# Code stores move to ScalarE's DMA queue, and the rank products alternate between two pairs of PSUM banks

## The chip, the cores and the metric

The kernel runs on one core of a Trainium2 chip. The metric is the device time of the whole kernel in microseconds, as the median of several runs. Before the change it is 1278.4 us, the median of 3 runs (1272.95 to 1280.36).

## The reference

Two graph layers over one dense 8192 x 8192 matrix `adj`, of which about 0.2% is nonzero, with 64 features a node.

```python
def layer0(features, adj, W):
    deg = jnp.sum(adj, axis=1, keepdims=True)
    neigh = adj @ features / (deg + 1.0)
    return jnp.concatenate([features, neigh], axis=-1) @ W.T

def layer1(inp, adj, weight, bias):
    support = inp @ weight
    mask = (adj != 0).astype(support.dtype)
    rank = jnp.cumsum(mask, axis=1)          # which nonzero of its row this is
    deg = rank[:, -1:]
    k = jnp.minimum(deg, 100.0)
    pos = rank - (deg - k)
    w = mask * jnp.where(pos > 0, 0.5 ** (k - pos), 0.0)
    return w @ support + bias

h = jnp.maximum(_layernorm(x), 0.0)
x = x + layer0(h, adj, L0_gnn_W)
h = jnp.maximum(_layernorm(x), 0.0)
x = x + layer1(h, adj, L1_gnn_weight, L1_gnn_bias)
```

## The kernel before

`adj` is read once, transposed and reversed, in 8 strips of 1024 nodes and 16 groups a strip; a group is 4 tiles of 128 x 1024 float32, 2 MB, and four groups fit into the buffer `adj`. For each group VectorE and ScalarE make the 0/1 mask, VectorE adds up the row sums, and TensorE makes three products: `l0` (layer 0), `tot` (running totals of the mask, for the next group) and `rank` (the rank of each nonzero within its group, plus the counts of all groups before). The counts come from `tot` by way of ScalarE's copy `before` and a small DMA from SP's queue, which puts them into row 0 of the group's mask; the first rank matmul of the group waits for that DMA. ScalarE's relu turns each half tile of rank (512 columns, one PSUM bank, two banks in turn) into a weight code. In 74 of the 128 groups the codes are stored to memory as bytes by SP's queue and read again in a last phase, from about 1100 us on, for the layer 1 product; in the other 54, at the ends of strips 1 to 7 ("direct" groups), the product is made at once in the PSUM tensor `part`. ScalarE's queue issues the 2 MB loads, one at the end of each group.

Of the kernel before, what the change touches and what calls it, by code (L numbers as in the profile page):

```python
# [22 lines left out]
ACT = mybir.ActivationFunctionType  # L23
# [42 lines left out]
def build_program(nc, x_t, adj_t, rows_t, w_t, weight, bias, out_t):  # L66
# [25 lines left out]
    def own(s):  # L92

        return slice(tiles - TILES * (s + 1), tiles - TILES * s)

    def place(tau):
        t = tau % TILES
        return tau - t + t % (TILES // 2) * 2 + t // (TILES // 2)
# [4 lines left out]
    with ExitStack() as ctx:  # L103
# [52 lines left out]
        pe_sums = w_direct[:].rearrange("p a c -> p (a c)").bitcast(F32)[:, 0:CHUNK]  # L156


        rank_ps = [psum("rank_a"), psum("rank_b")]
        l0_ps = psum("l0")  # L160
        tot_ps = psum("tot")
        part_ps = ctx.enter_context(nc.psum_tensor("part", [P, STRIP], F32))
# [111 lines left out]
        @block.sync  # L274
        def _(sp):
            def load(n):
                sp.dma_start(adj[:, n % SLOTS, :], adj_groups[n]).then_inc(adj_in[n % SLOTS], 16)

            def load_x(q):
                t0, t1 = pieces[q]  # L280
                sp.dma_start(x_all[:, t0:t1, :], x_t[:, t0:t1, :]).then_inc(x_in[q], 16)

            load_x(0)
            load_x(1)
            load_x(2)
            load(0)
            load_x(3)
            load(1)
            load_x(4)
            load(2)  # L290
            load(3)

            sp.wait_ge(consts, 2)
            for half in range(2):
                rows = halves[half]
                sp.dma_start(w1[rows, half, :], w_t[0:F, :]).then_inc(par_in, 16)
                sp.dma_start(w2[rows, half, :], w_t[F:2 * F, :]).then_inc(par_in, 16)
                sp.dma_start(wn[rows, half, :], weight).then_inc(par_in, 16)
                sp.dma_start(bias_col[rows, :], bias.unsqueeze(1)).then_inc(par_in, 16)

            def put_before(n):

                sp.wait_ge(before_ready, n + 1)
                for c in range(2):
                    row = F * c + n % groups * GROUP
                    sp.dma_start(mask[0:1, n % RING, :, chunks[c]], before[row:row + GROUP, n % RING, :]  # L306
                                 ).then_inc(before_in[n % RING], 16)

            def store(n):

                m = stored_index(n)
                sp.wait_ge(relu_done, 2 * GROUP * (n + 1))
                sp.dma_start(codes[m], code[:, m % RING].rearrange("p k i -> p (k i)")).then_inc(code_out[m % RING], 16)

            def first_supports(e):

                sp.wait_ge(lo_done, e + 1)
                for half in range(2):
                    row = own(e).start + half * (TILES // 2)
                    rows = support[0:1, own(e), :].rearrange("p (t half) f -> p half t f", half=2)[:, half]  # L320
                    for c in range(2):
                        sp.dma_start(support_v[F * c + row:F * c + row + TILES // 2, c, :], rows).then_inc(support_v_in, 16)

            put_before(0)
            for n in range(total):
                s, g = divmod(n, groups)
                if n + 1 < total:
                    put_before(n + 1)
                if s and g == SUPPORTS_AT:
                    first_supports(s - 1)  # L330
                if g == groups // 2:
                    if s:
                        sp.wait_ge(rank_v_ready, s)
                    sp.dma_start(adj_v[:], rows_t[s]).then_inc(adj_v_in, 16)
                if not is_direct(n):
                    store(n)


            for q in range(RING):
                sp.wait_ge(code_out[q], 16 * len(range(q, stored_total, RING)))  # L340
            for m, (s, g) in enumerate(code_groups):
                slot = m % CODE_SLOTS
                if m == 1:
                    sp.wait_ge(deg_ready, strips)
                elif 2 <= m < 7:
                    last = total - SLOTS + (0, 1, 2, 2, 3)[m - 2]
                    sp.wait_ge(mask_ready, last + 1)
                    sp.wait_ge(zeros_ready, last + 1)
                    sp.wait_ge(deg_added, last + 1 - PE_SUMS)
                    sp.wait_ge(l0_done, last + 1)  # L350
                elif 7 <= m < CODE_SLOTS:
                    sp.wait_ge(rank_done, 2 * tiles * strips)
                elif m >= CODE_SLOTS:
                    old = m - CODE_SLOTS
                    if by_dve[old]:
                        sp.wait_ge(dec_dve, decoded(by_dve, old))
                    if by_act[old]:
                        sp.wait_ge(dec_act, decoded(by_act, old))
                if m == groups - 2:

                    first_supports(strips - 1)
                sp.dma_start(code_rooms[slot][0], codes[stored_before[s] + g]).then_inc(code_in[slot], 16)

            last = strips - 1
            sp.wait_ge(y_ready, strips)
            sp.dma_start(out_t[:, last * TILES:, :], t_a[:] if last % 2 == 0 else t_c[:]).then_inc(last_done, 16)
            sp.wait_ge(last_done, 16)
# [3 lines left out]
        def _(pool):  # L371
# [50 lines left out]
            pool.wait_ge(wmax_part, 1)  # L422
            nc.gpsimd.partition_all_reduce(wm[:, 3:4], wm[:, 2:3], P, RMAX).then_inc(wmax_all, 1)

            for s in range(strips - 1):
                pool.wait_ge(y_ready, s + 1)
                pool.dma_start(out_t[:, s * TILES:(s + 1) * TILES, :], t_a[:] if s % 2 == 0 else t_c[:]
                               ).then_inc(out_done[s % 2], 16)
# [5 lines left out]
        def _(pe):  # L434
# [13 lines left out]
                ins.then_inc(totals_done, 1)  # L448

            def rank(n, k, c):  # L450
                step = 2 * (GROUP * n + k) + c
                if k == 0 and c == 0:
                    pe.wait_ge(before_in[n % RING], 32 * (n // RING + 1))
                if step >= 2:

                    pe.wait_ge(relu_done, step - 1)
                matrix = here_z if k == OWN_TILE else here
                for rows in halves:
                    ins = nc.tensor.matmul(rank_ps[c][rows, :], matrix[:, rows], mask[:, n % RING, k, chunks[c]], start=True,  # L459
                                           stop=True, skip_group_check=True)  # L460
                ins.then_inc(rank_done, 1)

# [23 lines left out]
            def direct(t):  # L486
# [4 lines left out]

                    pe.wait_ge(part_ready, s - 1)
                for c in range(2):
                    pe.wait_ge(relu_done, 2 * t + c + 1)
                    for rows in halves:
                        ins = nc.tensor.matmul(part_ps[rows, chunks[c]], support[:, place(tau), rows], w_direct[:, t % 2, chunks[c]],  # L496
                                               start=opening, stop=True, skip_group_check=True)
# [119 lines left out]
                direct(t)  # L617


            o_ps = [[rank_ps[0][:], rank_ps[1][:]], [part_ps[:, 0:CHUNK], part_ps[:, CHUNK:STRIP]]]  # L620

            e_last = strips - 1
            end_late = {4: [end_h1t], 6: [end_support, end_own]}
# [6 lines left out]
                    ins = nc.tensor.matmul(e1_ps[halves[c], :], merge[:], feat_o[c][:], start=True, stop=True)  # L630
                ins.then_inc(fin_ps, 1)

            pe.wait_ge(relu_done, 2 * tiles * strips)
            end_agg(e_last)
            for m, (s, g) in enumerate(code_groups):
                nth = m - code_start[s]
# [42 lines left out]
        def _(act):  # L679
# [26 lines left out]
                act.dma_start(adj[:, n % SLOTS, :], adj_groups[n]).then_inc(adj_in[n % SLOTS], 16)  # L706

            def relu(n, k, c):
                step = 2 * (GROUP * n + k) + c
                act.wait_ge(rank_done, step + 1)  # L710
                if is_direct(n):
                    bias = rank_bias[:, 1:2] if k == OWN_TILE else 0.0
                    nc.scalar.activation(w_direct[:, k % 2, chunks[c]].bitcast(I16), rank_ps[c][:], ACT.Relu, bias=bias,  # L713
                                         scale=CODE_UNIT).then_inc(relu_done, 1)
                else:
                    bias = rank_bias[:, 0:1] if k == OWN_TILE else 0.0
                    nc.scalar.activation(code[:, stored_index(n) % RING, k, chunks[c]], rank_ps[c][:], ACT.Relu, bias=bias  # L717
                                         ).then_inc(relu_done, 1)

            def rank_v_copy(s):  # L720
                act.wait_ge(rank_v_ready, s + 1)
# [67 lines left out]
            for n in range(total):  # L789
# [10 lines left out]
                for k in range(GROUP):  # L800
# [6 lines left out]
                    if k == 0 and n + 2 < total:  # L807
                        find_zeros(n + 2)
                    relu(n, k, 1)
                    if (k, 1) == fetch_at:  # L810
                        fetch_before(n + 1)
                    if s == 0 and (n, k) in squares_at:
# [22 lines left out]
            def sums_out(s):  # L835
                act.wait_ge(l1_done, products_done(stored_before[s + 1]))
                if s:

                    act.wait_ge(fin_ps, s)
                nc.scalar.activation(feat_o[0][:], rank_ps[0][:] if s % 2 == 0 else part_ps[:, 0:CHUNK], ACT.Copy  # L840
                                     ).then_inc(o_act, 1)

            for m, (s, g) in enumerate(code_groups):
# [18 lines left out]
        def _(dve):  # L862
# [213 lines left out]
            def sums_out(s):  # L1076
                dve.wait_ge(l1_done, products_done(stored_before[s + 1]))
                if s:

                    dve.wait_ge(fin_ps, s)  # L1080
                nc.vector.tensor_copy(feat_o[1], rank_ps[1][:] if s % 2 == 0 else part_ps[:, CHUNK:STRIP]).then_inc(o_dve, 1)

            def result(s):

# [57 lines left out]
```

## Times and profile before

| | |
|---|---|
| median of 3 runs | 1278.4 us |
| the profiled execution: time, span | 1276.77 us, 1275.0 us |
| granted TensorE clock | 0.989 |
| busy: PE, DVE, ACT | 1148.6, 980.4, 938.5 us |
| DMA moved | 354.70 MB, mean 278 GB/s |
| relu of 128 x 512 into `code` (L717), each | 0.60 us |
| ScalarE's mask over 128 x 1024 (L695), each | 1.05 us |
| issue of a store or a load (L313, L706) | 0.33 us |
| rank matmuls of two groups, from first to first (352.06 to 367.57 us) | 15.5 us |

Busy time is the time in which an engine executes; the profile also tells what released an engine that had been waiting. PE is TensorE's matmuls and PEld its weight loads; ACT is ScalarE, DVE VectorE, POOL GpSimd. SPq and ACTq are the instructions by which an engine issues a DMA. A name such as L459 is a line of the kernel. `rank_a` and `rank_b` are the two PSUM banks of the rank product.

### The profile page before, as it was taken

Reading aid. Unit: us, or ns where it says so; the run is one execution under the profiler, and the core shown is the slowest. Engines: PE = TensorE matmul, PEld = TensorE weight load, DVE = VectorE, ACT = ScalarE, POOL = GpSimd, SP = SyncE. Lnnn points to the kernel's source line nnn. Section 1 sums busy time; section 2 is a strip of 40 time slices with the busy share of each in tenths; the row PEclk is TensorE's granted clock in tenths of the full one; section 3 lists DMA queues with packets and bytes.
Section 4 is the critical chain, followed back from the end, with each engine's and each line's share of the span. In section 5 each row is a group of like instructions: output and inputs, shape, how many; then the busy total and the mean of one; then the engine's idle time right before and its main releaser. Section 6 shows DMA issues by size and latency. Waiting matters only on the chain.

```text
span 1275.0 us, 18427 instructions
## 1 busy us (share of the span) xinstructions
PE 1148.6 (90%) x7165; PEld 473.0 (37%) x7165; DVE 980.4 (77%) x556; ACT 938.5 (74%) x1440; POOL 16.1 (1%) x48
## 2 busy tenths in 40 slices
PE   2988888888888988899899989998999899989998
PEld 0422333333323432343234334443444344434443
DVE  6387788877878797769677887788777977688685
ACT  2677767777777777777777777777777778658774
POOL 2000000000000000000000000000000000000000
PEclk9999999999999999999999999999999999989999
DMA  8498978996899679867877688668776777349872
GB/s 332 166 323 324 321 290 321 340 331 230 313 339 342 253 264 338 321 250 274 315 281 263 249 302 296 257 241 304 270 265 255 272 288 278 142 159 367 288 274 89
DMA packets 45350, 354.70 MB, mean 278 GB/s; under 512 B 6672, under 2 KB 7696, under 8 KB 28880
## 3 DMA queue, kind: packets, MB, share of 16 engines
q10 hardware_dynamic: 17856, 260.05, 56.3%
q1 hardware_dynamic: 26848, 91.64, 18.6%
q0 software_dynamic: 560, 1.84, 0.5%
q8 instruction: 57, 0.93, 0.3%
q14 instruction: 29, 0.24, 0.1%
HBM read 311.53 MB, written 40.89 MB: 276 GB/s over the span
## 4 chain that ended last, share of the span: by engine, by line
PE 61%; DMA 22%; ACT 9%; issue 3%; DVE 2%; SPq 2%; POOL 1%; DVEq 0%; ACTq 0%; POOLq 0%
PE l L481 21%; DMA mask<-before 19%; PE rank_a L459 7%; PE part L496 7%; PE tot L445 6%; PE rank_b L459 6%; PE part L653 4%; ACT code L717 3%; DMA adj<-adj_t 3%; PE rank_a L653 2%; PE rank_b L653 2%; ACT before L686 2%; ACT mask L695 2%; SPq L306 2%; PE e L517 1%
## 5 line engine op out<-in xcount | busy, mean ns | idle before, releaser
L481 PE MATMUL l<-adj,h_all 128*64 128x512 f32 x2048 | 531.4, 598 | 0.0
L970 DVE TENSOR_TENSOR deg_acc<-deg_acc,adj 128x4096 f32<-128x4096 f32 x117 | 517.0, 4419 | 0.0
L956 DVE TENSOR_SCALAR mask<-adj 128x3072 bf16<-128x3072 f32 x128 | 225.0, 1758 | 174.4 <-DMA adj<-adj_t 125.7
L459 PE MATMUL rank_a<-mask,here 128*64 128x512 bf16 x768 | 152.6, 393 | 77.3 <-DMA mask<-before 72.0
L717 ACT ACTIVATE code<-rank_a 128x512 uint8<-128x512 f32 x222 | 132.4, 596 | 62.4 <-PE rank_a L459 62.2
L481 PEld LDWEIGHTS l<-adj,h_all 128*64 128x64 f32 x2048 | 145.9, 138 | 73.7 <-issue 10.5
L717 ACT ACTIVATE code<-rank_b 128x512 uint8<-128x512 f32 x222 | 132.5, 597 | 36.1 <-PE rank_b L459 35.1
L459 PE MATMUL rank_b<-mask,here 128*64 128x512 bf16 x768 | 151.1, 389 | 8.3 <-ACT code L717 6.6
L695 ACT ACTIVATE mask<-adj 128x1024 bf16<-128x1024 f32 x128 | 134.9, 1054 | 6.4 <-DMA adj<-adj_t 6.4
L496 PE MATMUL part<-w_direct,support 128*64 128x512 bf16 x864 | 129.9, 380 | 0.1
L686 ACT ACTIVATE before<-tot,before_bias 128x512 bf16<-128x512 f32 x128 | 87.9, 687 | 51.8 <-PE tot L445 50.2
L713 ACT ACTIVATE w_direct<-rank_b 128x512 int16<-128x512 f32 x162 | 96.6, 597 | 27.2 <-PE rank_b L459 26.4
L713 ACT ACTIVATE w_direct<-rank_a 128x512 int16<-128x512 f32 x162 | 96.8, 598 | 25.3 <-PE rank_a L459 20.3
L459 PEld LDWEIGHTS rank_b<-mask,here 128*64 128x64 bf16 x768 | 44.1, 110 | 181.1 <-ACT code L717 83.5
L459 PEld LDWEIGHTS rank_a<-mask,here 128*64 128x64 bf16 x768 | 43.3, 108 | 181.5 <-DMA mask<-before 99.0
L445 PE MATMUL tot<-mask,later 128*64 128x512 bf16 x768 | 105.9, 383 | 0.7 <-DVE mask L956 0.7
L496 PEld LDWEIGHTS part<-w_direct,support 128*64 128x64 f16 x864 | 49.6, 110 | 75.0 <-issue 32.1
L717 ACT ACTIVATE code<-rank_b,rank_bias 128x512 uint8<-128x512 f32 x74 | 50.8, 687 | 13.3 <-PE rank_b L459 7.7
L445 PEld LDWEIGHTS tot<-mask,later 128*64 128x64 bf16 x768 | 43.4, 111 | 44.1 <-issue 6.6
L459 PE MATMUL rank_a<-mask,here_z 128*64 128x512 bf16 x256 | 49.8, 385 | 10.7 <-ACT code L717 10.7
L1100 DVE TENSOR_SCALAR adj<-adj 128x2560 int16<-128x2560 uint8 (+1 forms) x38 | 56.8, 1547 | 1.3 <-DMA adj<-codes 1.3
L851 ACT ACTIVATE adj<-adj 128x1536 int16<-128x1536 uint8 (+1 forms) x37 | 56.4, 1587 | 1.1 <-DMA adj<-codes 1.1
(170 smaller groups left out, 1010.1 us busy)
## 6 DMA issues: line engine op xcount, KB each, us to landing
adj<-adj_t ACTq DMA_DIRECT2D x124, 2048.0 KB, 8.7
codes<-code SPq DMA_DIRECT2D x74, 512.0 KB, 8.9
adj<-codes SPq DMA_DIRECT2D x40, 512.0 KB, 5.2
adj<-adj_t SPq DMA_DIRECT2D x4, 2048.0 KB, 17.5
mask<-codes SPq DMA_DIRECT2D x16, 512.0 KB, 5.5
code<-codes SPq DMA_DIRECT2D x9, 512.0 KB, 5.3
deg_acc<-codes SPq DMA_DIRECT2D x9, 512.0 KB, 5.2
mask<-before SPq DMA_DIRECT2D x256, 4.0 KB
```

Source lines behind the costliest of these rows:

```text
L445: ins = nc.tensor.matmul(tot_ps[halves[c], :], matrix[:, tiles - 1 - tau:2 * tiles - 1 - tau], mask[:, n % RING, k, chunks[c]], start=tau ...
L459: ins = nc.tensor.matmul(rank_ps[c][rows, :], matrix[:, rows], mask[:, n % RING, k, chunks[c]], start=True, stop=True, skip_group_check=True)
L481: ins = nc.tensor.matmul(l0_ps[halves[c], :], h_all[:, place(tau), :], adj[:, n % SLOTS, cols], start=tau == 0, stop=True, skip_group_chec ...
L496: ins = nc.tensor.matmul(part_ps[rows, chunks[c]], support[:, place(tau), rows], w_direct[:, t % 2, chunks[c]], start=opening, stop=True, ...
L653: ins = nc.tensor.matmul(o_ps[s % 2][c], support[:, place(g * GROUP + k), :], w[:, k * STRIP + c * CHUNK:k * STRIP + (c + 1) * CHUNK], sta ...
L686: nc.scalar.activation(before[:, n % RING, :], tot_ps[:], ACT.Identity, bias=before_bias[:, 0:1]).then_inc(before_ready, 1)
L695: nc.scalar.activation(mask[:, n % RING, OWN_TILE, :], adj[:, n % SLOTS, OWN_TILE * STRIP:], ACT.Abs_reciprocal_sqrt, scale=ZERO_SCALE, bi ...
L713: nc.scalar.activation(w_direct[:, k % 2, chunks[c]].bitcast(I16), rank_ps[c][:], ACT.Relu, bias=bias, scale=CODE_UNIT).then_inc(relu_done, 1)
L717: nc.scalar.activation(code[:, stored_index(n) % RING, k, chunks[c]], rank_ps[c][:], ACT.Relu, bias=bias).then_inc(relu_done, 1)
L956: nc.vector.tensor_scalar(mask[:, n % RING, 0:OWN_TILE, :].rearrange("p k i -> p (k i)"), adj[:, n % SLOTS, 0:OWN_TILE * STRIP], 0.0, None ...
L970: nc.vector.tensor_tensor(deg_acc[:], deg_acc[:], adj[:, n % SLOTS, :], ALU.add).then_inc(deg_added, 1)
L1100: nc.vector.tensor_scalar(code_rooms[slot][1][:, cols], code_rooms[slot][0][:, cols], CODE_UNIT, None, ALU.mult).then_inc(dec_dve, 1)
```

## The change

- The stores of the codes are issued by ScalarE, after the first tile of the following group, into the queue that also has the loads. SP's queue keeps the counts (and small transfers); the load of `adj_v` goes to GpSimd's queue, behind its reduction of the weights, and the parameter loads are issued after the counts of group 2.
- The two rank banks become one tensor `rank` of 1024 columns. In groups that are neither direct nor the first of a strip, the tiles take turns between `rank` and `part`, and one relu of 1024 columns follows each tile. In all other groups relus stay at 512 columns, on `rank` alone.
- The counts of `relu_done` that other engines wait for follow from that.

```diff
@@ -92,6 +92,24 @@
     def own(s):
 
         return slice(tiles - TILES * (s + 1), tiles - TILES * s)
+
+    def whole_relu(n):
+
+        return n % groups > 0 and not is_direct(n)
+
+    def relus(n, k, c):
+
+        past = sum(GROUP if whole_relu(i) else 2 * GROUP for i in range(n))
+        return past + (k + 1 if whole_relu(n) else 2 * k + c + 1)
+
+    def last_in_bank(n, k, c):
+
+        t = GROUP * n + k
+        in_turn = whole_relu(n)
+        for old in reversed(range(max(t - 2, 0), t)):
+            if (old % 2 if whole_relu(old // GROUP) else 0) == (k % 2 if in_turn else 0):
+                return old // GROUP, old % GROUP, c
+        return None
 
     def place(tau):
         t = tau % TILES
@@ -156,7 +174,7 @@
         pe_sums = w_direct[:].rearrange("p a c -> p (a c)").bitcast(F32)[:, 0:CHUNK]
 
 
-        rank_ps = [psum("rank_a"), psum("rank_b")]
+        rank_ps = ctx.enter_context(nc.psum_tensor("rank", [P, STRIP], F32))
         l0_ps = psum("l0")
         tot_ps = psum("tot")
         part_ps = ctx.enter_context(nc.psum_tensor("part", [P, STRIP], F32))
@@ -290,14 +308,6 @@
             load(2)
             load(3)
 
-            sp.wait_ge(consts, 2)
-            for half in range(2):
-                rows = halves[half]
-                sp.dma_start(w1[rows, half, :], w_t[0:F, :]).then_inc(par_in, 16)
-                sp.dma_start(w2[rows, half, :], w_t[F:2 * F, :]).then_inc(par_in, 16)
-                sp.dma_start(wn[rows, half, :], weight).then_inc(par_in, 16)
-                sp.dma_start(bias_col[rows, :], bias.unsqueeze(1)).then_inc(par_in, 16)
-
             def put_before(n):
 
                 sp.wait_ge(before_ready, n + 1)
@@ -306,11 +316,14 @@
                     sp.dma_start(mask[0:1, n % RING, :, chunks[c]], before[row:row + GROUP, n % RING, :]
                                  ).then_inc(before_in[n % RING], 16)
 
-            def store(n):
-
-                m = stored_index(n)
-                sp.wait_ge(relu_done, 2 * GROUP * (n + 1))
-                sp.dma_start(codes[m], code[:, m % RING].rearrange("p k i -> p (k i)")).then_inc(code_out[m % RING], 16)
+            def load_parameters():
+                sp.wait_ge(consts, 2)
+                for half in range(2):
+                    rows = halves[half]
+                    sp.dma_start(w1[rows, half, :], w_t[0:F, :]).then_inc(par_in, 16)
+                    sp.dma_start(w2[rows, half, :], w_t[F:2 * F, :]).then_inc(par_in, 16)
+                    sp.dma_start(wn[rows, half, :], weight).then_inc(par_in, 16)
+                    sp.dma_start(bias_col[rows, :], bias.unsqueeze(1)).then_inc(par_in, 16)
 
             def first_supports(e):
 
@@ -328,12 +341,8 @@
                     put_before(n + 1)
                 if s and g == SUPPORTS_AT:
                     first_supports(s - 1)
-                if g == groups // 2:
-                    if s:
-                        sp.wait_ge(rank_v_ready, s)
-                    sp.dma_start(adj_v[:], rows_t[s]).then_inc(adj_v_in, 16)
-                if not is_direct(n):
-                    store(n)
+                if n == 1:
+                    load_parameters()
 
 
             for q in range(RING):
@@ -422,6 +431,10 @@
             pool.wait_ge(wmax_part, 1)
             nc.gpsimd.partition_all_reduce(wm[:, 3:4], wm[:, 2:3], P, RMAX).then_inc(wmax_all, 1)
 
+            for s in range(strips):
+                if s:
+                    pool.wait_ge(rank_v_ready, s)
+                pool.dma_start(adj_v[:], rows_t[s]).then_inc(adj_v_in, 16)
             for s in range(strips - 1):
                 pool.wait_ge(y_ready, s + 1)
                 pool.dma_start(out_t[:, s * TILES:(s + 1) * TILES, :], t_a[:] if s % 2 == 0 else t_c[:]
@@ -448,15 +461,16 @@
                 ins.then_inc(totals_done, 1)
 
             def rank(n, k, c):
-                step = 2 * (GROUP * n + k) + c
                 if k == 0 and c == 0:
                     pe.wait_ge(before_in[n % RING], 32 * (n // RING + 1))
-                if step >= 2:
-
-                    pe.wait_ge(relu_done, step - 1)
+                if last_in_bank(n, k, c):
+                    pe.wait_ge(relu_done, relus(*last_in_bank(n, k, c)))
+                if whole_relu(n) and k == 1 and n // groups > 1:
+                    pe.wait_ge(part_ready, n // groups - 1)
+                bank = part_ps if whole_relu(n) and k % 2 else rank_ps
                 matrix = here_z if k == OWN_TILE else here
                 for rows in halves:
-                    ins = nc.tensor.matmul(rank_ps[c][rows, :], matrix[:, rows], mask[:, n % RING, k, chunks[c]], start=True,
+                    ins = nc.tensor.matmul(bank[rows, chunks[c]], matrix[:, rows], mask[:, n % RING, k, chunks[c]], start=True,
                                            stop=True, skip_group_check=True)
                 ins.then_inc(rank_done, 1)
 
@@ -491,7 +505,8 @@
 
                     pe.wait_ge(part_ready, s - 1)
                 for c in range(2):
-                    pe.wait_ge(relu_done, 2 * t + c + 1)
+                    n = s * groups + tau // GROUP
+                    pe.wait_ge(relu_done, relus(n, tau % GROUP, c))
                     for rows in halves:
                         ins = nc.tensor.matmul(part_ps[rows, chunks[c]], support[:, place(tau), rows], w_direct[:, t % 2, chunks[c]],
                                                start=opening, stop=True, skip_group_check=True)
@@ -617,7 +632,7 @@
                 direct(t)
 
 
-            o_ps = [[rank_ps[0][:], rank_ps[1][:]], [part_ps[:, 0:CHUNK], part_ps[:, CHUNK:STRIP]]]
+            o_ps = [[rank_ps[:, 0:CHUNK], rank_ps[:, CHUNK:STRIP]], [part_ps[:, 0:CHUNK], part_ps[:, CHUNK:STRIP]]]
 
             e_last = strips - 1
             end_late = {4: [end_h1t], 6: [end_support, end_own]}
@@ -630,7 +645,7 @@
                     ins = nc.tensor.matmul(e1_ps[halves[c], :], merge[:], feat_o[c][:], start=True, stop=True)
                 ins.then_inc(fin_ps, 1)
 
-            pe.wait_ge(relu_done, 2 * tiles * strips)
+            pe.wait_ge(relu_done, relus(total - 1, GROUP - 1, 1))
             end_agg(e_last)
             for m, (s, g) in enumerate(code_groups):
                 nth = m - code_start[s]
@@ -706,16 +721,27 @@
                 act.dma_start(adj[:, n % SLOTS, :], adj_groups[n]).then_inc(adj_in[n % SLOTS], 16)
 
             def relu(n, k, c):
-                step = 2 * (GROUP * n + k) + c
-                act.wait_ge(rank_done, step + 1)
+
+                whole = whole_relu(n)
+                if whole and c == 0:
+                    return
+                cols = slice(0, STRIP) if whole else chunks[c]
+                act.wait_ge(rank_done, 2 * (GROUP * n + k) + c + 1)
                 if is_direct(n):
                     bias = rank_bias[:, 1:2] if k == OWN_TILE else 0.0
-                    nc.scalar.activation(w_direct[:, k % 2, chunks[c]].bitcast(I16), rank_ps[c][:], ACT.Relu, bias=bias,
+                    nc.scalar.activation(w_direct[:, k % 2, cols].bitcast(I16), rank_ps[:, cols], ACT.Relu, bias=bias,
                                          scale=CODE_UNIT).then_inc(relu_done, 1)
                 else:
                     bias = rank_bias[:, 0:1] if k == OWN_TILE else 0.0
-                    nc.scalar.activation(code[:, stored_index(n) % RING, k, chunks[c]], rank_ps[c][:], ACT.Relu, bias=bias
+                    bank = part_ps if whole and k % 2 else rank_ps
+                    nc.scalar.activation(code[:, stored_index(n) % RING, k, cols], bank[:, cols], ACT.Relu, bias=bias
                                          ).then_inc(relu_done, 1)
+
+            def store(n):
+
+                m = stored_index(n)
+                act.wait_ge(relu_done, relus(n, GROUP - 1, 1))
+                act.dma_start(codes[m], code[:, m % RING].rearrange("p k i -> p (k i)")).then_inc(code_out[m % RING], 16)
 
             def rank_v_copy(s):
                 act.wait_ge(rank_v_ready, s + 1)
@@ -807,6 +833,8 @@
                     if k == 0 and n + 2 < total:
                         find_zeros(n + 2)
                     relu(n, k, 1)
+                    if k == 0 and n and not is_direct(n - 1):
+                        store(n - 1)
                     if (k, 1) == fetch_at:
                         fetch_before(n + 1)
                     if s == 0 and (n, k) in squares_at:
@@ -837,7 +865,7 @@
                 if s:
 
                     act.wait_ge(fin_ps, s)
-                nc.scalar.activation(feat_o[0][:], rank_ps[0][:] if s % 2 == 0 else part_ps[:, 0:CHUNK], ACT.Copy
+                nc.scalar.activation(feat_o[0][:], rank_ps[:, 0:CHUNK] if s % 2 == 0 else part_ps[:, 0:CHUNK], ACT.Copy
                                      ).then_inc(o_act, 1)
 
             for m, (s, g) in enumerate(code_groups):
@@ -1078,7 +1106,7 @@
                 if s:
 
                     dve.wait_ge(fin_ps, s)
-                nc.vector.tensor_copy(feat_o[1], rank_ps[1][:] if s % 2 == 0 else part_ps[:, CHUNK:STRIP]).then_inc(o_dve, 1)
+                nc.vector.tensor_copy(feat_o[1], rank_ps[:, CHUNK:STRIP] if s % 2 == 0 else part_ps[:, CHUNK:STRIP]).then_inc(o_dve, 1)
 
             def result(s):
 
```

## Rows read from the trace of the kernel before

**Rows 1.** Chain of waits, 340 to 410 us: start us, us, what.

```profile
356.83 0.86 PE l L481 x4
357.69 0.22 PE rank_b L459 x2
357.90 0.88 PE tot L445 x8
...
358.81 0.69 ACT before L686
...
360.14 7.38 DMA mask<-before
```

**Rows 2.** Waits, 40 to 1040 us: total us, times, longest us.

```profile
PE rank_a L459 <- DMA mask<-before: 65.5, 47, 2.4
```

**Rows 3.** Stretches of time, one with all codes stored, one mostly direct.

```profile
210.00:270.00 60.00, 50.80 (x310) 17.78 (x310) 46.76 (x15) 47.13 (x78) 0.00 (x0) 1.00 0.92 352
...
930.00:990.00 60.00, 59.19 (x422) 26.47 (x420) 45.67 (x28) 45.83 (x75) 0.00 (x0) 1.00 0.68 247
```

The columns of rows 3 are the stretch and its length in us, busy us (instructions) of PE, PEld, DVE, ACT and POOL, the granted clock, the busy share of the DMA engines and GB/s.

## The prediction

> Where the change acts, in the groups whose codes are stored, the bound is a latency and not an engine. The counts that a group's first rank matmul needs leave SP's queue just behind a store of 512 KB and take 7.38 us to land; with 0.88 us for the totals and 0.69 us for their copy before it, and the issue between, that chain is some 9.6 us long, while PE has only one group and the next totals to hide it behind [rows 1]. PE's own work in such a group is four times (0.86 + 0.22 + 0.22) plus 0.88, or 6.1 us [rows 1]; a pair of groups around this place takes 15.5 us, 7.75 each. Over the strips PE's matmuls wait 65.5 us for these counts [rows 2].
>
> The change takes the store from in front of the counts, so most of these 65 us go. Not all of it is won: in the first strips the DMA engines are already 0.92 busy at 352 GB/s [rows 3], so a group of 2.62 MB can't go below about 6.9 us. I estimate 7.15 us where it was 7.75, over 74 stored groups 44 us. Groups with direct products are bound by PE, 59.19 of 60 us busy [rows 3], and keep their time. The two pairs of banks and the relu over 1024 columns give PE and ACT slack (two relus of 0.60 us become one of about 1.05 us), worth little by themselves once DMA is the bound, perhaps 3 us. Against it I set 4 us: the store now waits behind a 2 MB load in ACT's queue, its issue costs ACT 0.33 us a group, a whole relu starts only after the second rank, and the row load behind the GpSimd reduction may hold VectorE once. The last phase is untouched. Sum: 1278 - 44 - 3 + 4 = 1235 us.
>
> The strongest way to the other side: loads and stores in one queue run one after another, the stores land so late that ScalarE waits for its code buffers, and the loads behind them come late too; half a microsecond in each of 128 groups, less a partial gain from the counts, gives about 1295 us.
>
> I predict 1235 us, between 1212 and 1262, with chances of 0.88 for faster by over 0.5%, 0.07 for within 0.5%, and 0.05 for slower by over 0.5%.

## The result and the profile after

The kernel takes 1240.4 us after the change (median of 4 runs, 1237.2 to 1244.0), against 1279.4 us before (4 runs, 1273.0 to 1280.4). The ratio is 0.971, with a 95% interval of 0.969 to 0.974: 39 us less where 43 were forecast. The profiled execution took 1237.2 us, with a span of 1235.5 us and a granted clock of 0.994 (0.989 before).

The page after, its head, its DMA queues, and the rank product, the wide relus and the two kinds of store and load; columns as in the table of engines and in the view of groups (busy us, mean ns of one, idle us before it and what ended most of it):

```profile
PE 1127.2 (91%) x7165; PEld 473.2 (38%) x7165; DVE 979.7 (79%) x556; ACT 906.3 (73%) x1176; POOL 22.6 (2%) x56
...
q10 hardware_dynamic: 28512, 298.86, 66.1%
q1 hardware_dynamic: 15040, 50.74, 11.0%
...
L473 PE MATMUL rank<-mask,here 128*64 128x512 bf16 x1272 | 246.5, 387 | 66.4 <-DMA mask<-before 48.5
...
L737 ACT ACTIVATE code<-part 128x1024 uint8<-128x1024 f32 x66 | 67.5, 1023 | 12.8 <-PE part L473 11.8
...
adj<-adj_t ACTq DMA_DIRECT2D x124, 2048.0 KB, 8.8
codes<-code ACTq DMA_DIRECT2D x74, 512.0 KB, 7.6
```

The stores have moved to q10, ScalarE's queue, and land in 7.6 us. A relu over 1024 columns takes 1.02 us. PE's matmuls still wait 48.5 us for the counts over the whole kernel, 72.0 us before.

The chain of waits after, 340 to 410 us (its window begins a little earlier), against [rows 1]:

```profile
334.40 6.30 DMA mask<-before
...
346.43 10.21 DMA adj<-adj_t
...
357.90 7.10 DMA mask<-before
...
374.48 5.88 DMA mask<-before
```

In [rows 1] the turn of the chain has the counts' DMA in it with 7.38 us. Now that DMA takes 5.9 to 7.1 us, and one turn goes through a 2 MB load instead. The waits after, 40 to 1000 us, against [rows 2] (total us, times, longest):

```profile
DVE mask L984 <- DMA adj<-adj_t: 104.0, 53, 3.9
...
PE rank L473 <- DMA mask<-before: 44.0, 46, 3.0
...
ACT mask L710 <- issue: 34.9, 28, 3.0
...
PE rank L473 <- ACT code L737: 18.1, 31, 1.4
```

The matmuls' wait for the counts went from 65.5 to 44.0 us. It did not go away. (The windows end 40 us apart, as the kernels do.) The stretch with all codes stored, against [rows 3]:

```profile
210.00:270.00 60.00, 51.82 (x332) 19.64 (x331) 49.69 (x17) 46.33 (x51) 0.00 (x0) 1.00 0.95 353
```

PE makes 332 matmuls there instead of 310, and the DMA engines are 0.95 busy instead of 0.92. (The second stretch of rows 3 isn't comparable, as the kernel is in another strip by then.)

### The profile page after: what moved, and what is told of

Same layout as the page of the kernel before. It is cut to its first block, busy times and chain, and to the rows that moved or that the text cites. A ratio compares the mean times of both kernels' runs of the same rounds, so it can differ in the third digit from the quotient of the medians.

```text
span 1235.5 us, 18163 instructions
## 1 busy us (share of the span) xinstructions
PE 1127.2 (91%) x7165; PEld 473.2 (38%) x7165; DVE 979.7 (79%) x556; ACT 906.3 (73%) x1176; POOL 22.6 (2%) x56
## 4 chain that ended last, share of the span: by engine, by line
PE 62%; DMA 24%; ACT 6%; issue 4%; DVE 2%; SPq 1%; POOL 0%; ACTq 0%; DVEq 0%; POOLq 0%
PE l L495 22%; DMA mask<-before 13%; DMA adj<-adj_t 11%; PE rank L473 11%; PE part L511 7%; PE rank L668 5%; PE tot L458 5%; PE part L668 4%; ACT code L737 3%; PE part L473 2%; PE e L532 1%; ACT before L701 1%; SPq L316 1%; PE e L557 1%; DVE adj L1128 1%
## 5 line engine op out<-in xcount | busy, mean ns | idle before, releaser
L473 PE MATMUL rank<-mask,here 128*64 128x512 bf16 x1272 | 246.5, 387 | 66.4 <-DMA mask<-before 48.5
L732 ACT ACTIVATE w_direct<-rank 128x512 int16<-128x512 f32 x324 | 187.4, 598 | 45.4 <-PE rank L473 39.5
L737 ACT ACTIVATE code<-rank 128x1024 uint8<-128x1024 f32 (+1 forms) x180 | 162.4, 908 | 49.3 <-PE rank L473 48.7
L473 PEld LDWEIGHTS rank<-mask,here 128*64 128x64 bf16 x1272 | 72.0, 109 | 276.9 <-DMA mask<-before 75.6
L732 ACT ACTIVATE w_direct<-rank,rank_bias 128x512 int16<-128x512 f32 x108 | 74.2, 687 | 37.7 <-PE rank L473 32.4
L737 ACT ACTIVATE code<-part,rank_bias 128x1024 uint8<-128x1024 f32 x66 | 73.6, 1115 | 32.0 <-PE part L473 32.0
L737 ACT ACTIVATE code<-part 128x1024 uint8<-128x1024 f32 x66 | 67.5, 1023 | 12.8 <-PE part L473 11.8
L473 PE MATMUL rank<-mask,here_z 128*64 128x512 bf16 x248 | 47.8, 382 | 5.8 <-ACT code L737 5.7
L473 PE MATMUL part<-mask,here 128*64 128x512 bf16 x264 | 51.1, 382 | 0.0
L473 PE MATMUL part<-mask,here_z 128*64 128x512 bf16 x264 | 50.9, 381 | 0.0
```

The lines of the kernel that those rows point to most:

```text
L473: ins = nc.tensor.matmul(bank[rows, chunks[c]], matrix[:, rows], mask[:, n % RING, k, chunks[c]], start=True, stop=True, skip_group_check= ...
L732: nc.scalar.activation(w_direct[:, k % 2, cols].bitcast(I16), rank_ps[:, cols], ACT.Relu, bias=bias, scale=CODE_UNIT).then_inc(relu_done, 1)
L737: nc.scalar.activation(code[:, stored_index(n) % RING, k, cols], bank[:, cols], ACT.Relu, bias=bias).then_inc(relu_done, 1)
```

## Why the counts come when they do: a reading of both traces

This is one turn of the chain before the change; its rows at 357.90, 358.81 and 360.14 us (totals, copy, the next counts' DMA) stand in [rows 1]. The piece is start us, us, what:

```profile
344.56 7.46 DMA mask<-before
352.01 0.04 issue
352.06 0.43 PE rank_a L459 x2
...
358.79 0.02 issue
...
359.52 0.58 SPq L306
360.10 0.04 issue
```

The counts of a group land, PE works through the whole group (352.06 to 357.90, 5.84 us), and only then makes the totals from which the counts of the group after the next come. The loop therefore closes over two groups: 7.4 for the DMA, 5.8 for the group, 0.9 for the totals, 1.3 for copy and issue, with the gaps 15.5 us for two groups. In this stretch every second group waits for its counts and the other hardly does. It is not so everywhere: of the 63 stored groups past the start of the kernel that are not the first of their strip, 36 wait for their counts.

The same small DMA (two transfers of 4 KB) takes far less when no load is under way. The first of these pieces is from the start of the kernel before, when no load was under way, the second from a stored group a few microseconds later:

```profile
51.16 1.68 DMA mask<-before
...
72.35 9.07 DMA mask<-before
```

Over the same 63 stored groups, the time from the issue of the counts to the start of their last packet of data has a median of 7.2 us before and 6.1 us after; for the direct groups, where no store was about, it is 5.3 us in both. At the start of the kernel, with no load under way, it is 2.0 us. So about 1 of these 7 us goes with the store's place ahead of the counts. Another 0.8 us separates stored from direct groups; there are stores in the one and not in the other, and the DMA engines are busier (0.92 and 0.68 in [rows 3]), and the traces don't separate the two. Some 3 us go with the 2 MB loads, which the change leaves alone, and 2 are the transfer by itself. The Trainium skill, "DMA: Bandwidth & Descriptors", section "Queues, rings and completion order", says that each DMA engine goes round between the queues that have work, a packet at a time. The traces fit that: a queue of its own takes the counts out from behind the store (7.2 to 6.1 us), but not out from among the packets of the other queue. They don't single it out, as the third experiment below reaches 6.2 us with the store still in the queue of the counts.

## The experiments

Three runs take the change apart, and three test what the first three left open. All times are medians, with the kernel before run beside them on the same chip: 1275.8 us for the first three, 1275.5 us for the others.

### 1. The queues alone: 1250.5 us

The kernel before with only the queue part of the change. Two places of it, the first in SP's program and the second in ScalarE's:

```diff
-                if not is_direct(n):
-                    store(n)
 ...
                     relu(n, k, 1)
+                    if k == 0 and n and not is_direct(n - 1):
+                        store(n - 1)
```

with `adj_v` by GpSimd's queue and the parameter loads behind the counts of group 2, as in the diff of the change.

Expected: 

> The kernel before with the queue part of the change alone: stores from ScalarE's queue, adj_v by GpSimd's, parameter loads after the counts of group 2; rank banks and relus as before. Theory A (the loop over two stored groups sets their pace: 7.4 us for the counts to land, about 2.3 us ahead of it for totals, copy and issue, and 5.8 us of PE work from the first rank to the next totals, 15.5 us together): counts land about 1 us sooner, each stored group is 0.5 us shorter, 1245 to 1253 us in all. Rival B (the gain came from the banks and the whole relu, PE's waits for relus): 1270 to 1279 us.

Measured: 1250.5 us, ratio 0.980 (0.977 to 0.984), 25 us less. The matmuls' wait for counts, 40 to 1000 us of each, before (first row) and with the queues alone:

```profile
PE rank_a L459 <- DMA mask<-before: 65.0, 46, 2.4
...
PE rank_a L454 <- DMA mask<-before: 38.3, 39, 3.0
```

The time lies in the range of theory A and outside that of B: the queues carry about two thirds of the result. Theory A's size for a stored group was not met, though. From one of ScalarE's copies of the counts to the next, the 63 stored groups took 8.31 us each in the mean before and 8.07 us here, 0.24 us less and not 0.5. The rest of the gain lies elsewhere: the 52 groups with direct products measured the same way took 8 us less together (each of these figures is from one profiled execution).

### 2. The banks alone: 1279.9 us

The kernel after, with the queue part undone (stores, `adj_v` and parameters by SP's queue as before).

Expected: 

> The kernel after the change with the queue part undone: stores from SP's queue ahead of the counts, adj_v and parameters by SP's queue; two pairs of banks and one relu a tile kept. Theory A: the body of a stored group is up to 0.6 us shorter (5.2 for 5.8 us), which half counts in the loop, but counts land as late as before: 1262 to 1272 us. Rival B: most of the 39 us, 1240 to 1250 us.

Measured: 1279.9 us, ratio 1.001 (0.998 to 1.004), no change. This is beside both theories: neither 1262 to 1272 nor 1240 to 1250. The trace shows a shorter body of the group, and a lower clock. Its timeline, around the totals and the wait for the counts (start us, us, engine, what, idle before it):

```profile
363.28 0.81 PE L463 MATMUL tot<-mask,later 128*64 128x512 bf16 x6
...
363.93 0.38 PE L463 MATMUL tot<-mask,later_z 128*64 128x512 bf16 x2
...
366.78 0.41 PE L478 MATMUL rank<-mask,here 128*64 128x512 bf16 x2 [2.48 <-DMA mask<-before]
...
367.02 1.82 PE L500 MATMUL l<-adj,h_all 128*64 128x512 f32 x4
...
368.64 0.64 PE L478 MATMUL rank<-mask,here 128*64 128x512 bf16 x2
```

the same place before:

```profile
367.57 0.41 PE L459 MATMUL rank_a<-mask,here 128*64 128x512 bf16 x2 [1.98 <-DMA mask<-before]
```

and the stretches around that wait, before (first fence) and with the banks alone (second); PE's busy us is the second number, the granted clock the third from the end:

```profile
365.20:367.50 2.30, 0.39 (x4) 0.00 (x0) 0.51 (x1) 0.94 (x2) 0.00 (x0) 1.00 1.03 399
367.50:371.00 3.50, 3.31 (x20) 1.20 (x22) 3.50 (x2) 2.90 (x5) 0.00 (x0) 1.00 1.00 373
```

```profile
363.90:366.80 2.90, 0.42 (x6) 0.02 (x2) 0.85 (x1) 2.08 (x3) 0.00 (x0) 1.00 0.99 404
366.80:370.20 3.40, 3.40 (x12) 1.12 (x14) 3.40 (x2) 1.14 (x2) 0.00 (x0) 0.55 1.00 398
```

PE got through its group sooner (the first ranks of the group at 357.7, its last totals done at 364.3) and so waited longer for counts that came no sooner: 2.48 us, where the same place before has 1.98 us. Behind that wait the granted clock is 0.55, nearly all of it the lower of the two levels (1.2 GHz); four passes of layer 0 take 1.82 us instead of 1.02, the next ranks 0.64 instead of 0.38. Before, the clock stays at 1.00 behind the wait. Over the whole kernel the granted clock was 0.975, against 0.989 before. The low clock comes behind many such waits: between 40 and 1050 us it lasts 51 us in all with the banks alone and 14 us before. The length of a wait does not decide it. Among the waits for counts of 1.9 us or more between 40 and 1000 us, the low clock sets in within 1.5 us of their end at 12 of 19 with the banks alone and at 3 of 15 before; and in the kernel after the change the matmuls wait 3.04 us at 350.15 us, and behind it four passes of layer 0 take 1.02 us, the time of the full clock.

### 3. The order alone: 1257.5 us

```diff
                 if n + 1 < total:
                     put_before(n + 1)
+                if n and not is_direct(n - 1):
+                    store(n - 1)
 ...
-                if not is_direct(n):
-                    store(n)
```

Expected: 

> The kernel before with one change: in SP's queue the store of a group is issued behind the next counts instead of ahead of them; everything else, queues and banks, as before. Theory A1 (what delayed the counts was the store ahead of them in the same queue): counts land 1 us or more sooner, 1245 to 1255 us, like the separate queue. Rival C (the queue must be separate: the store's packets hold up the counts wherever they are issued, or the store now delays something else): 1265 to 1280 us.

Measured: 1257.5 us, ratio 0.985 (0.980 to 0.990), 18 us less. It lies just above the range of A1 and outside that of C. Its interval and that of the queues alone (0.977 to 0.984) overlap. By the median, most of what the separate queue gives is had by not issuing the store just ahead of the counts. The counts come as soon as with the whole change: from their issue to their last packet 6.2 us in the median of the stored groups, 7.2 before and 6.1 after. Whether the 7 us between the two runs are real, and whether they come from the queue, is open: the run with the queues alone also moves the parameter loads, by which its first counts are issued at 24.3 us instead of 27.1.

### 4. A filler in front of the wait, with the banks alone: 1268.2 us

```diff
+                if k == 0 and c == 0:
+                    if whole_relu(n) and n > 4:
+                        pe.wait_ge(adj_in[n % SLOTS], 16 * (n // SLOTS + 1))
+                        for rows in halves:
+                            nc.tensor.matmul(rank_ps[rows, chunks[0]], h_all[:, 0, :], adj[:, n % SLOTS, chunks[0]],
+                                             start=True, stop=True, skip_group_check=True)
                     pe.wait_ge(before_in[n % RING], 32 * (n // RING + 1))
```

The filler also waits for the group's load and, as its wait is now the first, for the relu that frees the bank.

Expected: 

> The kernel with the banks and whole relus alone (stores from SP's queue, ahead of the counts), with a filler: in each stored group but the first few, just ahead of the wait for the counts, PE makes one layer 0 product of 512 columns more, 0.43 us, whose result is overwritten. Theory D (the banks do shorten a stored group, but PE then idles about 3 us for the counts, the granted clock falls after it, and that eats the gain): the filler cuts the idle stretch to 2.5 us, the clock goes from 0.975 to 0.985 or more, and some 30 us of added PE work cost nothing: 1265 to 1280 us. Rival E (the clock isn't what holds the banks' gain back): the clock stays at 0.975 and the time rises by half of the added work or more, 1290 to 1305 us.

Measured: 1268.2 us, ratio 0.993 (0.990 to 0.997), against 1.001 (0.998 to 1.004) without the filler: more work and less time. The filler was larger than expected: it ran in 62 groups, four passes each, which take 1.02 us in the timeline and not 0.43, 63.5 us in all (from this run's page):

```profile
L475 PE MATMUL rank<-adj,h_all 128*64 128x512 f32 x248 | 63.5, 592 | 0.0
```

The granted clock was 0.988 instead of 0.975, and the low clock lasted 17 us between 40 and 1050 us instead of 51. The same stretch of 60 us with the banks alone (first) and in this run:

```profile
330.00:390.00 60.00, 52.38 (x306) 19.66 (x306) 46.20 (x16) 41.30 (x46) 0.00 (x0) 0.91 0.83 312
...
330.00:390.00 60.00, 56.68 (x360) 20.64 (x358) 48.63 (x16) 46.83 (x50) 0.00 (x0) 1.00 0.93 348
```

Theory D holds and E falls: the lower clock took much of the banks' gain. An estimate of its size: of the 51 us at the lower clock 37 are more than before, and at half speed they cost up to 19 us of PE's time; the banks' gain elsewhere is 11 to 12 us.

### 5. The banks and the order: 1245.5 us

The kernel of run 2 with the edit of run 3.

Expected: 

> The kernel with the banks and whole relus alone, and in SP's queue each store issued behind the next counts; ScalarE's and GpSimd's queues as before the change. Theory D: with the counts landing about 1 us sooner the banks pay, as they do beside the separate queue: 1238 to 1248 us. Rival E (the banks add nothing to the order of the queue): 1252 to 1262 us, as with the order alone.

Measured: 1245.5 us, ratio 0.976 (0.970 to 0.983), granted clock 0.994. Theory D again: once the counts come sooner, by whichever means, the banks pay; here 12 us on top of the 1257.5 of the order alone, though these two intervals (0.970 to 0.983, 0.980 to 0.990) overlap a little.

### 6. After, with relus of 512 columns everywhere: 1227.6 us

```diff
-                if whole and c == 0:
-                    return
-                cols = slice(0, STRIP) if whole else chunks[c]
+                cols = chunks[c]
```

and `relus` counts two for each tile.

Expected: 

> The kernel after the change, with two relus of 512 columns a tile in every group; queues and the turns between two pairs of banks as after. Theory F (the two pairs of banks shorten PE's work in a group; the width of the relu does not matter): 1237 to 1245 us. Rival G (the whole relu carries what the banks' part of the change gives): 1248 to 1254 us, as with the queues alone.

Measured: 1227.6 us, ratio 0.962 (0.957 to 0.966), below the range of either theory and clear of the 0.969 to 0.974 of the change. By the ratios, the two pairs of banks are worth 1.85% of the time before on top of the queues (0.980 to 0.962), 24 us, and the whole relu takes 12 of them back (0.962 to 0.971). The waits of this run, 40 to 1000 us:

```profile
PE rank L473 <- DMA mask<-before: 41.7, 34, 2.6
...
ACT mask L710 <- DMA adj<-adj_t: 19.3, 21, 2.0
...
PE rank L473 <- ACT code L735: 7.3, 9, 1.2
```

PE waits 7.3 us for relus instead of 18.1; the wait for the counts is nearly the same. The timelines show the place. First the change, then this run, at the head of a group whose load comes late:

```profile
350.15 0.41 PE L473 MATMUL rank<-mask,here 128*64 128x512 bf16 x2 [3.04 <-DMA mask<-before]
...
350.52 1.76 DVE L984 TENSOR_SCALAR mask<-adj 128x3072 bf16<-128x3072 f32 x1 [3.01 <-DMA adj<-adj_t]
350.57 1.06 ACT L710 ACTIVATE mask<-adj 128x1024 bf16<-128x1024 f32 x1 [2.58 <-issue]
...
351.68 1.02 ACT L737 ACTIVATE code<-rank 128x1024 uint8<-128x1024 f32 x1
```

```profile
349.08 0.41 PE L473 MATMUL rank<-mask,here 128*64 128x512 bf16 x2 [1.49 <-DMA mask<-before]
...
349.59 0.60 ACT L735 ACTIVATE code<-rank 128x512 uint8<-128x512 f32 x1 [1.20 <-PE rank L473]
...
351.98 1.06 ACT L710 ACTIVATE mask<-adj 128x1024 bf16<-128x1024 f32 x1 [1.79 <-DMA adj<-adj_t]
```

With one relu a tile, ScalarE makes its mask for the group after the next first, and with it waits for that group's load (its own row says only "issue"; VectorE's mask of the same group, released by the load, starts at the same time); the relu of tile 0 comes 1.5 us behind the first rank. With two, the first half is done 0.5 us behind the first rank, ahead of the mask.

## Why the prediction was right in its time, and where its steps were wrong

**The time.** 1235 us was forecast, between 1212 and 1262, and faster; 1240.4 us was measured, 39 us less than before. That the sum came so close is luck: the counts were given too much and the banks too little, and the two nearly cancelled. In the profiled executions the gain lies where it was forecast, for the most part: of some 40 us, 31 are in 63 stored groups (8.31 to 7.83 us each in the mean), 5 in groups with direct products, which were to keep their time, 3 at the start of the kernel, and none in the last phase (172.5 and 172.6 us from its first code read on).

**The main cause.** The store of 512 KB was issued in SP's queue just ahead of the counts that TensorE's next rank product waits for. That was forecast, and it holds: with only the queues changed the kernel took 1250.5 us, ratio 0.980 (0.977 to 0.984), and with only the store put behind the counts in the same queue 1257.5 us, ratio 0.985 (0.980 to 0.990). The wait of the matmuls for the counts fell from 65.0 to 38.3 us with the queues alone, and their time from issue to last packet from 7.2 to 6.2 us (median of the stored groups) with the order alone.

**That most of the 65 us in which the matmuls wait for counts would go was wrong.** After the whole change 44.0 us are left. The step behind it was that the counts would be quick once nothing lay ahead of them in their queue. From their issue to their last packet it was 7.2 us before (median of the stored groups) and 6.1 us after, with the 2 MB loads still under way beside them; in groups without any store it is 5.3 us in both, and 2.0 us where no load is under way. The store ahead of them was about 1 us of 7.

**The hiding was misread.** The prediction had each transfer of counts hidden by one group's work and the next totals. In the trace, where groups wait for counts, the loop closes over two groups: the counts land, PE works through the whole group, and only then come the totals for the counts of the group after the next, 7.4 + 5.8 + 0.9 + 1.3 and the gaps making 15.5 us for two groups. So 1 us less in the DMA is at most half a microsecond a group, and, what was missed altogether, PE's time through the ranks of a group counts in the same loop. The 44 us from the counts went by 7.75 us a group, read in one stretch, and an estimate of 7.15 after the change. The queues alone gave 25 us, and the 63 stored groups went from 8.31 to 8.07 us in the mean; only 36 of them wait for their counts before the change.

**The banks were given 3 us; the sign of their parts was missed.** What they do depends on the rest. By themselves, with the stores left in SP's queue, they gave nothing: 1279.9 us beside 1275.8, ratio 1.001 (0.998 to 1.004). PE was done sooner and waited longer for the same counts (2.48 us where it had been 1.98; 71.1 us in all instead of 65.0, between 40 and 1000 us); behind such waits the granted clock fell more often to its lower level of 1.2 GHz, 51 us in all against 14 before, and the mean clock went from 0.989 to 0.975. A filler product of 1.02 us in front of that wait in 62 groups brought the clock back to 0.988 and the time down to 1268.2 us, with more work done. This is a cost that the prediction did not have at all. The Trainium skill, "TensorE: Matmul & The Clock Gate", section "HAM oscillation — how this bites in real kernels", tells of a matmul kernel in which a DMA wait in each step of the loop makes the next step start at the lower clock; here the trace agrees for 12 of the 19 waits of 1.9 us or more (at one of them a clock of 0.55 in the 3.4 us behind it), and not for the other 7. On top of the queues, where counts come sooner, the banks and the wide relu gave 11 us (the ratio went from 0.980, 0.977 to 0.984, to 0.971, 0.969 to 0.974).

**"Two relus of 0.60 us become one of about 1.05 us" was right and of no use.** The wide relu takes 1.02 us and ScalarE's busy time fell from 938.5 to 906.3 us, but ScalarE was not the bound. With the two pairs of banks kept and relus of 512 columns the kernel took 1227.6 us, ratio 0.962 (0.957 to 0.966): the wide relu costs some 12 us (the whole change has 0.971, 0.969 to 0.974). PE's matmuls waited 18.1 us for it and 7.3 us for the narrow ones. In the timeline the wide relu of a group's first tile comes behind ScalarE's mask, which waits for a load. Whether that order or the width itself costs most of the 12 us was not separated; a wide relu put ahead of the mask was not tried.

**The DMA floor.** It was forecast that stored groups could not go below about 6.9 us, as the DMA engines were 0.92 busy. This remains an estimate: they are 0.95 busy after the change in the same stretch (210 to 270 us), and loads of 2 MB, which had 3.5% of the chain between 75 and 1050 us, now have 14% between 75 and 1010. Loads decide more of the kernel than before, but the floor was not reached: the 63 stored groups take 7.83 us in the mean after the change, and 7.72 with relus of 512 columns.

**The cost of 4 us** was set against the gain for the stores in ScalarE's queue, the wide relu's later start and the load of `adj_v`. The strongest way to the other side was that the stores would land late behind the loads, and hold up ScalarE. They land in 7.6 us, sooner than before (8.9), and no wait of ScalarE for its code buffers is among those of the profile. That rival did not occur. The load of `adj_v` behind GpSimd's reduction held VectorE once, for 2.2 us. The wide relu's later start was the term that was mis-sized: it costs the 12 us told above.

## What to carry to other kernels

When a small transfer that an engine waits for shares a queue with a bulk one, issue the small one first; here that alone gave most of what a queue of its own gave (18 of 25 us by the medians), and neither takes it out from among the packets of bulk loads in other queues. Follow a chain of waits until it closes, and count how many steps of the loop one turn covers: both the size of a gain and the work that shares it come from that. A change that only lets TensorE reach a wait sooner can give back what it gains, when the clock falls behind the longer idle stretch, so compare the granted clock as well as the waits; and fewer, wider instructions on an engine that is not the bound can make the one that is wait for their first result.

## What the runs showed of the hardware beyond what was expected

- A wait of TensorE's matmuls of 1.98 us left the granted clock at 1.00; one of 2.48 us, in the same place of the kernel with the banks alone, was followed by 3.4 us at 0.55. One of 3.04 us in the kernel after the change was not, so the wait's length alone does not tell. Of the waits for counts of 1.9 us or more, 12 of 19 were followed by the lower clock with the banks alone, and 3 of 15 before. What else decides it was not tested.
- Two transfers of 4 KB came to their last packet 2.0 us after their issue with no load under way, and (medians) 5.3 us beside 2 MB loads in another queue, 6.1 us beside loads and stores there, 6.2 us with the store just behind them in their own queue, and 7.2 us with a store of 512 KB just ahead there.
- More work made the kernel faster: 62 filler products of 1.02 us each, 63.5 us of TensorE's time, took the kernel from 1279.9 to 1268.2 us (ratios 1.001 and 0.993).
